# Second attention: the mask bias added by VectorE into SBUF instead of by TensorE into the score bank

**Profiler page.** One profiled execution on the slowest core, in us unless ns is written; L12 is line 12 of the kernel. 1 busy time (PEld: TensorE's weight loads), 2 busy tenths in 40 slices (PEclk: granted clock), 3 DMA queues, 4 the chain that ended last, 5 costly groups with the idle time before them and its releaser, 6 DMA issues.

```text
span 1011.5 us, 14340 instructions
## 1 busy us (share of the span) xinstructions
PE 879.5 (87%) x4693; PEld 648.6 (64%) x4696; DVE 678.9 (67%) x1496; ACT 574.1 (57%) x1459; POOL 420.9 (42%) x366
## 2 busy tenths in 40 slices
PE   4898798998899899999968775999706999999797
PEld 2556677886688777887724574666404767767586
DVE  7784987677875887532358655566796666666555
ACT  2325455656465555656758755344366777777653
POOL 0013747346454656340038733765621554554000
PEclk9999999999999999999989976999956999999999
DMA  6101000100101000040050011200020000000000
GB/s 223 31 1 37 16 27 17 37 27 1 27 16 48 17 27 17 1 162 0 1 221 1 1 32 32 84 26 18 4 94 1 6 7 6 6 6 2 1 16 26
DMA packets 16257, 33.42 MB, mean 33 GB/s; under 512 B 5952, under 2 KB 9280, under 8 KB 15168
## 3 DMA queue, kind: packets, MB, share of 16 engines
q1 hardware_dynamic: 16192, 32.60, 9.7%
HBM read 31.03 MB, written 1.05 MB: 32 GB/s over the span
## 4 chain that ended last, share of the span: by engine, by line
PE 65%; DVE 21%; ACT 7%; POOL 3%; issue 2%; DVEq 1%; ACTq 1%; DMA 0%; SPq 0%; POOLq 0%
PE ps L1853 8%; PE ps L2202 4%; PE ps L1883 4%; PE ps L1846 4%; PE ps L2168 4%; PE ps L1868 3%; PE ps L2237 3%; PE ps L2291 3%; PE ps L1910 3%; PE ps L2143 3%; PE ps L2210 2%; DVE df L1302 2%; PE ps L1926 2%; PE ps L1887 2%; PE ps L2139 2%
## 5 line engine op out<-in xcount | busy, mean ns | idle before, releaser
L1853 PE MATMUL ps<-yhi,whi 128*128 128x512 f32 x192 | 88.1, 459 | 15.0 <-DVEq L1320 8.6
L1853 PE MATMUL ps<-yhi,wlo 128*128 128x512 f32 x192 | 77.2, 402 | 0.0
L1853 PE MATMUL ps<-ylo,whi 128*128 128x512 f32 x192 | 76.7, 399 | 0.0
L1178 ACT ACTIVATE p<-ps,negm 128x128 f32<-128x128 f32 (+1 forms) x128 | 53.0, 424 | 40.6 <-DVE negm L1743 40.6
L728 POOL TENSOR_TENSOR ish<-ish,tabs 128x512 f32<-128x512 f32 x28 | 35.7, 1274 | 88.2 <-DVE ish L1762 88.2
L549 POOL TENSOR_TENSOR rshq<-rshq,tabqs 128x512 f32<-128x512 f32 x16 | 20.5, 1283 | 118.0 <-DVE rshq L1319 118.0
L1743 DVE TENSOR_REDUCE negm<-ps 128x1 f32<-128x128 f32 (+1 forms) x128 | 39.7, 353 | 43.4 <-PE ps L2204 43.4
L520 POOL TENSOR_TENSOR nf<-nf,nb 128x256 f32<-128x256 f32 x24 | 22.9, 954 | 106.5 <-DVE db L1276 106.5
L1868 PE MATMUL ps<-wo,ot 128*128 128x256 f32 x256 | 60.7, 380 | 0.7 <-ACT ot L820 0.7
L815 ACT ACTIVATE pta<-ps 128x512 f32<-128x512 f32 x32 | 19.2, 599 | 71.7 <-PE ps L1897 71.6
L1302 DVE RECIPROCAL df<-df 128x256 f32<-128x256 f32 x32 | 56.1, 1752 | 1.1
(11 more groups left out here) (344 smaller groups left out, 2843.3 us busy)
## 6 DMA issues: line engine op xcount, KB each, us to landing
wst<-in_wset SPq DMA_DIRECT2D x16, 384.0 KB, 3.1
hw<-in_hw SPq DMA_DIRECT2D x1, 4608.0 KB, 14.9
ust<-in_w SPq DMA_DIRECT2D x3, 1024.0 KB, 5.1
wvst<-in_wv SPq DMA_DIRECT2D x4, 512.0 KB, 3.8
wo<-in_wo SPq DMA_DIRECT2D x8, 256.0 KB, 2.6
wtern<-in_w SPq DMA_DIRECT2D x2, 1024.0 KB, 5.9
wi<-in_wi SPq DMA_DIRECT2D x16, 128.0 KB, 2.1
kt<-in_kt SPq DMA_DIRECT2D x4, 256.0 KB, 4.3
```

Of the source, the lines that this page charges most:

```text
L1178: act.activation(p1[h][:, cols], score_bank[h][:, cols], ACT.Exp, bias=negm1[h][:, q:q + 1], accum_out=sums1[h][:, q:q + 1]).then_inc(a_ex ...
L1853: last = pe.matmul(out_[:, :], wt[x][:, c, mt * P:(mt + 1) * P], yt[:, c, w * HALF:(w + 1) * HALF], start=(m == 0), stop=(m == 5))
```

**Starting point.**

| | before |
|---|---|
| median of 3 runs | 1010.55 us (1010.3 to 1012.32) |
| profiled execution: time, span | 1013.26 us, 1011.5 us |
| TensorE busy | 879.5 us (87%) |
| VectorE busy | 678.9 us (67%) |
| ScalarE busy | 574.1 us (57%) |
| GpSimd busy | 420.9 us (42%) |
| second attention in the span | about 765 to 952 us |
| between 850 and 900 us: PE, DVE, ACT, POOL busy | 50.00, 34.63, 35.88, 23.99 us |
| granted TensorE clock, share of full speed: 750 to 771 us, 771 to 800 us, 800 to 950 us | 0.50, 0.91, 1.00 |

**Task.**

```python
allowed = keep & causal[None]
scores = jnp.einsum('bqhd,bkhd->bhqk', qh, kh) * SCALE
scores = jnp.where(allowed[:, None], scores, NEG)      # NEG = -1e9
attn = jax.nn.softmax(scores, -1)
out = jnp.einsum('bhqk,bkhd->bqhd', attn, v).reshape(b, s, H * VDIM)
return out @ o_w.T
```

**Modification.** TensorE no longer multiplies the bias into the bank. VectorE adds `biasb` to the scores on the way from the bank to `p1[h]` in SBUF (two additions for each head), waits for its own writes, and takes the maxima from `p1[h]`. ScalarE's exponentials read `p1[h]` in place. The wait for the bias moves from TensorE to VectorE.

```diff
                 for q, cols in enumerate(KEYS):
-                    act.activation(p1[h][:, cols], score_bank[h][:, cols], ACT.Exp, bias=negm1[h][:, q:q + 1],
+                    act.activation(p1[h][:, cols], p1[h][:, cols], ACT.Exp, bias=negm1[h][:, q:q + 1],
                                    accum_out=sums1[h][:, q:q + 1]).then_inc(a_exp, 1)
...
+            KEY_WIDTH = (P, T)
+
             def negmax1(t, h):
+                if t < 4:
+                    dve.wait_ge(a_bias, (3, 4, 7, 8)[t])
                 dve.wait_ge(a_scores, 2 * t + h + 1)
                 for q, cols in enumerate(KEYS):
-                    dve.tensor_reduce(negm1[h][:, q:q + 1], score_bank[h][:, cols], AX.X, ALU.max, negate=True).then_inc(a_negmax, 1)
+                    ch.did(dve.tensor_tensor(p1[h][:, cols], score_bank[h][:, cols], biasb[:, 2 * (t % 4) + q, 0:KEY_WIDTH[q]], ALU.add))
+                for q, cols in enumerate(KEYS):
+                    if q == 0:
+                        ch.wait()
+                    dve.tensor_reduce(negm1[h][:, q:q + 1], p1[h][:, cols], AX.X, ALU.max, negate=True).then_inc(a_negmax, 1)
...
                 pe.wait_ge(q_ready, max(q_index(p, h, w) for h in range(2)) + 1 - QR0)
-                if p == 0:
-                    pe.wait_ge(a_bias, (3, 4, 7, 8)[s])
                 if t:
                     pe.wait_ge(a_exp, 4 * t)
                 for h in range(2):
                     bank = score_bank[h]
                     for q, (c0, width) in enumerate(((0, P), (P, T))):
-                        pe.matmul(bank[:, c0:c0 + width], iqa[p % 2][h][:, s * T + q * P:s * T + (q + 1) * P], kct[:, s * T:s * T + width],
-                                  start=True, stop=False)
-                        last = pe.matmul(bank[:, c0:c0 + width], identb[:, :], biasb[:, 2 * s + q, 0:width], start=False, stop=True)
+                        last = pe.matmul(bank[:, c0:c0 + width], iqa[p % 2][h][:, s * T + q * P:s * T + (q + 1) * P],
+                                         kct[:, s * T:s * T + width], start=True, stop=True)
                     last.then_inc(a_scores, 1)
```

**Forecast.** The loop of latencies at 5.85 us would replace TensorE's 5.78 us as the period. Steady tiles +2, last three +1.6 and start +1 us sum to about +4.6 us: 1015 us, range 1007 to 1021 us.

**Outcome.** About level: a run takes 0.47% more time than it did.

| | before | after |
|---|---|---|
| median of 7 runs | 1012.64 us (1010.3 to 1014.15) | 1016.87 us (1015.35 to 1019.81) |
| ratio to before, 95% interval | | 1.0047 (1.003 to 1.0064) |
| span of the profiled execution | 1011.5 us | 1014.4 us |
| TensorE, VectorE, ScalarE, GpSimd busy | 879.5, 678.9, 574.1, 420.9 us | 871.8, 709.8, 573.3, 420.7 us |

The change costs 0.47%, or 4.8 us. TensorE lost 7.7 us of busy time, VectorE gained 30.9.

A forecast was written before the change was run, and what follows sets the result against it.

The forecast's parts named there:

- sum of 4.6 us: Second attention: steady tiles +2 us, last three tiles +1.6 us, start +1 us, giving 1015 us.
- the steady tiles: Second attention: period goes from TensorE's 5.78 to the loop's 5.85 us, 0.07 x 28 tiles, +2 us.
- the end: Last three tiles, bound by the loop already, lose about 0.55 us each, +1.6 us.
- TensorE is the limit before and would save 0.34 us a tile, 10 us in all.: Steady second attention: without bias products TensorE alone falls to about 5.44 us a tile; not expected to arrive.
- The loop of 5.30 us grows to about 5.85.: Second head's transposes to the next: 5.30 + 0.70 - 0.17 = 5.83 us, near 5.85 with slower exponentials.
- the two additions: VectorE, on the loop: 0.28 us for 128 columns and 0.41 for 256, a little overlapped 0.62 us.
- the wait for their writes: VectorE, on the loop: 0.08 us for waiting out the additions' writes before the maxima.
- the scores gave back: First head's scores, on the loop: 0.17 us saved by dropping its bias products.
- the exponentials, reading SBUF and not the score bank: ScalarE, on the loop: a little slower from SBUF than the bank, 5.83 to near 5.85 us.
- The second head's additions end just when ScalarE is ready for them.: VectorE in each tile: the second head's additions add nothing more to the loop.
- +1 at the start: Start of the second attention: the first maxima come after the additions, +1 us.
- The way to the other side, shorter maxima or additions.: VectorE: loop stays near 5.6 us, 28 x 0.17 us saved, 1007.5 us; faster by over 0.2% had chance 0.2.

**Why the prediction was right.**

The prediction was 1015 us, 4.5 us above before, with 58% on slower; the kernel takes 4.8 us more (ratio 1.0047, 1.003 to 1.0064). The cause it named is the one that the runs show: **VectorE's additions for the first head lie on a loop of latencies that ran just under TensorE's work in each tile, and with them the loop (5.87 us) is longer than TensorE's work in a tile was before (5.77 us).** The loop runs from the transposes of the second head's probabilities through the first head's scores of the next tile, their additions and maxima on VectorE, the exponentials of both heads on ScalarE with a copy of transposed probabilities between them, and the second head's sums and normalisation, to the next such transposes. With the additions for the second head alone the loop (5.49 us in the last tiles) stayed under TensorE's work, and the kernel ran faster than before (1009.04 us, ratio 0.9978, period 5.55 us); with those for the first head alone it did not, and the kernel ran slower (1016.47 us, ratio 1.0054, period 5.79 us). TensorE and VectorE have the same amount of work in both.

That the number came so close is partly luck. The prediction set the loop at 5.85 us and TensorE's work at 5.78, only 0.07 us apart, with terms of the loop that were off by up to 0.12 us and offset each other. Its sum of 4.6 us had the steady tiles too small (2 us, 3.3 measured) and the end too large (1.6 us, 1.1 measured), and the stage grew by 5.5 us in the traces.

Point by point:

- *TensorE is the limit before and would save 0.34 us a tile, 10 us in all.* Right in kind, too small in size. With the bias products left out and nothing in their place the kernel took 997.29 us (ratio 0.9869), the period fell from 5.77 to 5.33 us and the stage by 13.4 us. The products' own rows in the chain of waits gave 0.34 us; the float32 products beside them became 0.10 us shorter too. That did not enter the sum, since the loop took over.
- *The loop of 5.30 us grows to about 5.85.* It measured 5.31 before, in the last tiles, and 5.87 after. The terms offset each other a little: the two additions took 0.63 us on the chain as estimated (0.62), the wait for their writes 0.02 instead of 0.08, the scores gave back 0.21 instead of 0.17, and the exponentials, reading SBUF and not the score bank, cost 0.14 for both heads (0.99 and 0.89 us against 0.92 and 0.82) instead of 0.02. That last term was taken too small. The exponentials of the two heads on the chain of the kernel before, in one of its last tiles:

```profile
942.22 0.92 ACT p L1178 x4
...
943.52 0.82 ACT p L1178 x4
```

- *The second head's additions end just when ScalarE is ready for them.* So they were to add nothing to the loop, and that was nearly right. In the trace VectorE finishes the second head's maxima at 863.21, and ScalarE starts its exponentials at 863.34, held by the copy that precedes them (timeline of the changed kernel):

```profile
862.60 0.61 DVE L1751 TENSOR_REDUCE negm<-p 128x1 f32<-128x128 f32 x2
...
862.97 0.47 ACT L1190 ACTIVATE pt<-ps 128x384 f32<-128x384 f32 x1
...
863.34 0.39 ACT L1178 ACTIVATE p<-p,negm 128x128 f32<-128x128 f32 x1
```

  With that copy moved ahead of the first head's exponentials the period fell only from 5.87 to 5.79 us, and VectorE's additions and maxima of both heads then stood in a row on the chain. The second head's half of the change was not quite free, though: with the additions for the first head alone the period was 5.79 us, so the second head's half adds 0.08 to it, about what its exponentials grew by (0.07).
- *The sum: +2 us in the steady tiles, +1.6 at the end, +1 at the start.* Measured in the traces: +2.37 in 24 steady tiles, 0.10 in each and not 0.07, and +0.93 in tiles 0 to 5, which the prediction counted with the steady ones, +3.3 in all; +1.12 at the end, +1.09 at the start. At the end two tiles, not three, had been bound by the loop before. The stage grew by 5.5 us; 4.8 us came through in the times.
- *The way to the other side, shorter maxima or additions.* It did not come. Maxima over SBUF took 287 and 409 ns for 128 and 256 columns, against 292 and 415 from the score bank; the additions 286 and 415 ns. Groups of instructions, 800 to 930 us, before and then after (busy us, mean ns, idle before):

```profile
L1743 DVE TENSOR_REDUCE negm<-ps 128x1 f32<-128x256 f32 x44 | 18.2, 415 | 0.0
...
L1743 DVE TENSOR_REDUCE negm<-ps 128x1 f32<-128x128 f32 x44 | 12.8, 292 | 27.3 <-PE ps L2204 27.3
```

```profile
L1747 DVE TENSOR_TENSOR p<-ps,biasb 128x256 f32<-128x256 f32 x44 | 18.2, 415 | 0.0
L1751 DVE TENSOR_REDUCE negm<-p 128x1 f32<-128x256 f32 x44 | 18.0, 409 | 0.0
...
L1751 DVE TENSOR_REDUCE negm<-p 128x1 f32<-128x128 f32 x44 | 12.6, 287 | 1.5
L1747 DVE TENSOR_TENSOR p<-ps,biasb 128x128 f32<-128x128 f32 x44 | 12.6, 286 | 6.6 <-PE ps L2208 6.6
```

  The Trainium skill, "VectorE: DVE Perf Modes", in the section on the TRN2 errata, gives a float32 addition of N columns as (N + 151)/0.96 ns, which makes an estimate of 291 and 424 ns here; the trace agrees within about 2%. The same section's table gives a VectorE instruction that reads SBUF a fixed cost 62 cycles lower than one that reads PSUM, where the score bank lies, an estimate of 65 ns by that page's clock. The maxima in this trace became 5 and 6 ns shorter, so here the measurement decides against it.

What stays open: times and traces do not fit each other fully. With the additions for the second head alone the stage is 4.6 us shorter in the trace and the kernel only 2.2 us faster in the times; with those for the first head alone the stage is 2.7 us longer and the kernel 5.5 us slower; with ScalarE's copies moved ahead of the exponentials in the changed kernel the stage is 3.5 us longer and the kernel 6.2 us slower. These three lie 2.3 to 2.8 us above what their stages say, against the same runs of the kernel before; the kernel without any bias lies 0.2 us above, the changed kernel, measured against other runs, 0.7 below. The 95% interval of the ratio leaves the trace's figure out for the second head alone (0.4 to 4.0 us faster) and for the copies moved ahead (4.2 to 8.2 us slower). Between the first head alone and the second head alone the two agree, 7.2 us of stage and 7.4 of time, and the main reading rests on that difference. In the six traces the stage begins between 765.7 and 769.2 us after code that all share; whether that accounts for the rest was not tried.

**What to carry to other kernels.**

An engine that the profile shows without a gap can have a loop of latencies only a little below it; look for it where that engine's other work runs out (here the last tiles, 5.31 us against 5.77), because that margin, 0.46 us, is the most that can be added to the loop free of charge, and it shrinks by what is taken off the engine. When work is taken off the busy engine, ask of each piece where in the loop it lands: moving the bias to VectorE cost 2.7 us of the stage, by the traces, for the head whose result is awaited next, and saved 4.6 us for the head that waits behind ScalarE's work on the other one.

**What the runs showed of the hardware.**

- Bfloat16 products of 128 and 256 columns between float32 products cost more than their own rows: leaving four of them out took 0.44 us off a tile, where their rows in the chain of waits sum to 0.34.
- ScalarE's exponentials got dearer when they read SBUF, in place, instead of the score bank: 396 against 372 ns for 128 columns and 495 against 478 for 256 (800 to 930 us). VectorE's maxima hardly changed, 287 against 292 and 409 against 415 ns.
- VectorE's wait for its own two writes, with a semaphore, left 0.02 us on the chain.
